# A decoder block on one core: the turn ahead of the query product, the first shared quad moved to the border of the expert halves

## Chip, cores and metric

The kernel runs on one core of a Trainium2 chip. The metric is device time in microseconds of one execution; less is better.

## The reference

A decoder layer with normalisation behind each sublayer, on 64 sequences of 64 tokens of 128 numbers (4096 tokens):

```
x = layernorm(x + mamba_like(x))                       # scan over each sequence, "mixer"
x = layernorm(x + cross_attention(ctx_1024, latents=x))# 16 heads of 64, keys from ctx and latents
x = layernorm(x + ffn(x))
# cross_attention: q = ln(x) Wq;  k, v = [ln(ctx), ln(x)] Wkv;  softmax(q k / 8) v Wout
# ffn: logits = x @ router_w.T + router_bias;  scores = softmax(logits);  top 4 of 32 experts, rescaled
#      h = silu(x gate_w[e].T) * (x up_w[e].T);  expert_out = h down_w[e].T   (all 128 wide)
#      out = sum_k score_k * expert_out[topk_k]  + (silu(x sgate_w.T) * (x sup_w.T)) @ sdown_w.T   (512 wide)
```

## The kernel before

Each engine has its own program, and semaphores order them. Behind the mixer stage comes attention in 16 batches `k` of four sequences, each in eight units (step `s` of a batch). A unit holds four pairs of heads of one sequence. `Wq` and `Wk` are multiplied into one matrix per head beforehand, as are `Wv` and `Wout`. In each step TensorE runs, in this order: the scores of the unit two steps on (`psS`, line 1082); the product of probabilities and values of the present unit (`O`, `psO`, line 1090); a piece of the query product of the next batch (`query`, bank `psQ`, line 941), whose first piece waits for the low part of the latents (`s_ll`, `lat_lo`); the turn, four transposes of the normalised probabilities `pnorm` of the next unit into `psT` (line 1116); in step 0 the transposes of the next keys (`kvtok`); and the projection (line 1054). ScalarE makes the exponentials (`probs`), copies query pieces (`qT`) and `oT_hi`. VectorE makes the row maxima (`nmx`), `oT_lo`, copies `psT` to `pT`, and then makes the reciprocal `rec`. GpSimd multiplies them into `pnorm` (VectorE itself does from batch 11 on, `BUSY`).

Finished tokens are routed while later batches run. The tokens form two halves of 16 tiles of 128. For the first half, batches 9 to 12 count the choices (`rank_all`, `rank_low`, `count`, `places`) and find each row's slot; GpSimd scatters the rows with 64 indirect DMAs (`scatter`, `some(n)` of them in each step of batches 11 to 15) into `xs_rows[0]`, sorted by expert and padded to 96 tiles. Behind the last batch comes a drain, written by hand: the last two pairs of tiles are finished and routed, the second half is counted, and GpSimd sends its 64 scatters.

The experts run in quads of four tiles, 24 quads for each half (`NQ` = 48 in all, `NS0 * NB` = 24). For quad `n`: SyncE loads the rows (`xj`), TensorE turns them (`turn_rows`), ScalarE copies (`copy_rows`), VectorE copies the weights of the four experts out of `w3` (`staged`, into `ws`), TensorE makes gate and up products (`gate_up`), ScalarE the silu (`gate`), VectorE their product (`hidT`), TensorE the down product (`down_rows`), ScalarE copies it (`copy_down`) and SyncE stores it to `y_rows`. `expert_steps` runs these in a software pipeline over steps `k`, each with four positions `u`. At the border (step `NS0 - 1`) the two turns of the second half's first quads wait for all scatters.

GpSimd gathers the results of the first half's tokens behind its scatters (64 indirect DMAs, `got`), and those of the second half when all quads are stored; VectorE weighs and adds them (`weigh`, `sums`). The shared expert (`turn`, `hidden`, `down`, `shared`) also works in quads `q` of four tiles, eight of them. Quad 0 stands in the drain, between the routing of the last tiles; quads 1 to 7 follow the experts. Its hidden rows lie where the experts' first weights go, so `staged` of quad 0 waits for `s_dp`.

Of the kernel before, what the change touches and what calls it, by code (L numbers as in the profile page):

```python
# [16 lines left out]
P = 128  # L17
# [17 lines left out]
GT = 16  # L35
# [623 lines left out]
def back_phase(nc, ctx, t, w, ctx_in, xall, xs_rows, y_rows, out, bank, sems, rest, base):  # L659
# [13 lines left out]
    FEW = 4  # L673
    BUSY = 11
# [78 lines left out]
    ws = [a.at(f"w_now{j}", [P, 3 * P], at) for j, at in enumerate(ws_at)]  # L753
    place = a.sb("place", [P, GT, E])
# [207 lines left out]
    def sync(sp):  # L962
# [15 lines left out]
        sp.wait_ge(s_Np, LAST)  # L978
# [42 lines left out]
    def tensor(pe):  # L1021
# [41 lines left out]
        def step(k, par, first=0):  # L1063
            prep, front, core, tail = active(k)
            for s in range(first, UNITS):
# [37 lines left out]

                n, p2, i, there = piece(k, par, s)
# [47 lines left out]
        def turn(q):  # L1152
            pe.wait_ge(s_x2c, 2 * q + 2)
            at_least(pe, s_xl, q)
            if q == 0:
                pe.wait_ge(s_q, LAST)
            if q == SH0:
                pe.wait_ge(s_x, NQ)
            for i in range(G4):
                last = pe.transpose(XT_[:, i * P:i * P + P], xall[:, G4 * q + i, :], t["ident"][:, :])  # L1160
            last.then_inc(s_xt, 1)

        def hidden(q, c):
            if c == 0:
                pe.wait_ge(s_xl, q + 1)
            if q == SH0 and c < 2:
                pe.wait_ge(s_hj, NQ)
# [16 lines left out]
        def turn_rows(k, u):  # L1184
            n, j, r, there = quad(k, u)
            if there:
                pe.wait_ge(s_ld[j], r * 16 + 16)
                at_least(pe, s_x, n - 1)
                if isinstance(n, int) and n == 0:
                    pe.wait_ge(s_xl, SH0)  # L1190
                if isinstance(n, int) and n == 1:
                    pe.wait_ge(s_sh, SH0)
                for i in range(G4):
                    last = pe.transpose(eX[j % 2][:, i * P:i * P + P], xj[j][:, i, :], t["ident"][:, :])
                last.then_inc(s_xp, 1)

        def gate_up(k, u):
            n, j, r, there = quad(k, u)
            if there:
                pe.wait_ge(s_x, n + 1)  # L1200
                pe.wait_ge(s_ws, n * G4 + G4)
                at_least(pe, s_hj, n - 1)
                for i in range(G4):
                    for dst, lo in ((eG, 0), (eU, P)):
                        last = pe.matmul(dst[j % 2][:, i * P:i * P + P], ws[j * G4 + i][:, lo:lo + P], x4[j % 2][:, i * P:i * P + P],  # L1205
# [3 lines left out]
        def down_rows(k, u):  # L1209
            n, j, r, there = quad(k, u)  # L1210
            if there:
                pe.wait_ge(s_hj, n + 1)
                at_least(pe, s_y, n - 1)
                if isinstance(n, int) and n == 0:
                    pe.wait_ge(s_ee, 2)
                if isinstance(n, int) and n == 1:
                    pe.wait_ge(s_pl, 6)
                for i in range(G4):
                    last = pe.matmul(eY[j % 2][:, i * P:i * P + P], hT[j % 2][:, i * P:i * P + P], ws[j * G4 + i][:, 2 * P:3 * P],  # L1219
# [22 lines left out]
        turn(0)  # L1242
# [12 lines left out]
        pe.wait_ge(s_ei, 6)  # L1255
        pe.wait_ge(s_incl, 2)
        pe.matmul(psN[0:1, P:2 * P], eidq[:, 1:2], t["ident"][:, :], start=True, stop=True).then_inc(s_ep, 1)

        pe.wait_ge(s_sg, 4 * SH0)
        pe.wait_ge(s_hs, 4 * SH0)  # L1260
        pe.wait_ge(s_wt, 96)
# [14 lines left out]
    def scalar(act):  # L1276
# [60 lines left out]
        def turn(q):  # L1337
            act.wait_ge(s_xt, q + 1)
            at_least(act, s_up, 4 * (q - 1))
            if q == SH0:  # L1340
                act.wait_ge(s_yp, NQ)
            act.activation(sxh[q % 2][:, :], XT_[:, :], ACT.Copy).then_inc(s_xh, 1)

        def hidden(q, c):
            act.wait_ge(s_gp, q * 4 + c + 1)
            at_least(act, s_hs, q * 4 + c - 1)
            if q == SH0 and c < 2:
                act.wait_ge(s_hj, NQ)
            act.activation(sgs[c % 2][:, :], TB[c % 2][:, :], ACT.Silu).then_inc(s_sg, 1)

        def copy_rows(k, u):
            n, j, r, there = quad(k, u)
            if there:
                act.wait_ge(s_xp, n + 1)
                if isinstance(n, int) and n < 2:
                    act.wait_ge(s_up, 4 * SH0)
                at_least(act, s_g, n - 1)
                act.activation(x4[j % 2][:, :], eX[j % 2][:, :], ACT.Copy).then_inc(s_x, 1)  # L1358

        def gate(k, u):  # L1360
            n, j, r, there = quad(k, u)
            if there:
                act.wait_ge(s_g, n + 1)
                if isinstance(n, int) and n < 2:
# [691 lines left out]
```

## Time and profile before

| | |
|---|---|
| median of 3 runs | 962.7 us (960.82 to 965.58) |
| the profiled execution | 964.89 us |
| its span, first to last instruction | 962.7 us |
| TensorE busy | 884.3 us, 92% |
| VectorE busy | 712.8 us, 74% |
| ScalarE busy | 609.5 us, 63% |
| GpSimd busy | 459.9 us, 48% |
| mean granted clock of TensorE | 0.98 |

The busy shares are means over stages of different kinds; the stages are the mixer (to about 180 us), attention (to 677), the drain (to 697), the experts (to 862), and the shared quads with the gathers (to the end).

### The profile page before, as it was taken

How to read it: one execution, taken by the hardware profiler on the slowest of the kernel's cores; microseconds unless marked ns; L12 is line 12 of the kernel's file. 1: busy time of each engine (PE TensorE's matmuls, PEld its weight loads, DVE VectorE, ACT ScalarE, POOL GpSimd, SP SyncE). 2: the span in 40 equal slices, each digit the busy share in tenths (PEclk: the TensorE clock that was granted, in tenths of full speed). 3: DMA queues.
4: the chain of work that ended last, by engine and by line, in shares of the span. 5: the costliest groups of instructions: out<-in, count | busy, mean ns of one | idle time of the engine just before them, and what ended most of it. 6: DMA issues, size and time to landing. Idle time of an engine off the chain costs nothing.

```text
span 962.7 us, 19660 instructions
## 1 busy us (share of the span) xinstructions
PE 884.3 (92%) x5992; PEld 746.7 (78%) x5992; DVE 712.8 (74%) x1732; ACT 609.5 (63%) x1807; POOL 459.9 (48%) x539
## 2 busy tenths in 40 slices
PE   6899998999999999999989999999799969999970
PEld 4566666788888888888877878887699969988770
DVE  3878998766677767777678888879786636886663
ACT  6757766687777777777756777766355535543324
POOL 3001004364344434444336664535277777767773
PEclk9999999999999999999999999999999989999995
DMA  9642300000000000000000150001657758861214
GB/s 287 237 182 98 120 1 12 12 12 8 5 13 11 11 0 11 11 12 12 2 12 12 32 173 23 27 26 34 185 161 214 214 151 218 220 179 48 53 46 117
DMA packets 86935, 77.07 MB, mean 80 GB/s; under 512 B 8785, under 2 KB 76753, under 8 KB 85969
## 3 DMA queue, kind: packets, MB, share of 16 engines
q1 hardware_dynamic: 78672, 59.43, 20.7%
q0 software_dynamic: 8192, 16.79, 6.4%
q8 instruction: 34, 0.56, 0.2%
q14 instruction: 37, 0.30, 0.1%
HBM read 38.44 MB, written 35.65 MB: 77 GB/s over the span
## 4 chain that ended last, share of the span: by engine, by line
PE 55%; DVE 12%; POOL 12%; issue 10%; ACT 9%; DMA 1%; DVEq 0%; SPq 0%; ACTq 0%; POOLq 0%
PE PA L1082 8%; PE PZ L1090 7%; POOL xs_rows L631 7%; PE PB L941 7%; PE PU L1054 6%; PE PB L1116 4%; ACT probs L1303 4%; POOL got L637 3%; PE PA L1205 2%; PE PZ L1205 2%; DVE nmx L1703 2%; PE PU L1219 2%; PE PA L372 2%; PE PB L341 2%; PE PZ L1173 2%
## 5 line engine op out<-in xcount | busy, mean ns | idle before, releaser
L1303 ACT ACTIVATE probs<-PA,nmx 128x128 f32<-128x128 f32 x512 | 181.5, 368 | 134.2 <-DVE nmx L1703 134.1
L1465 POOL TENSOR_TENSOR pnorm<-probs,rec 128x512 f32<-128x512 f32 x90 | 94.5, 1050 | 187.0 <-DVE rec L1742 186.9
L631 POOL DMA_INDIRECT xs_rows<-xall,rows x128 | 127.8, 998 | 43.7 <-issue 36.6
L637 POOL DMA_INDIRECT got<-y_rows,rows x128 | 127.7, 998 | 43.3 <-issue 37.5
L941 PE MATMUL PB<-lat_hi,m_parts 128*128 128x256 f32 x492 | 138.7, 344 | 4.6 <-DVE lat_lo L1691 4.3
L1082 PE MATMUL PA<-kvT,qT 128*128 128x128 f32 x1024 | 134.9, 274 | 0.0
L1090 PE MATMUL PZ<-pT,kvtok 128*128 128x512 f32 x256 | 131.9, 597 | 1.5 <-DVE pT L1722 1.4
L1722 DVE COPY pT<-PB 128x512 f32<-128x512 f32 x128 | 88.1, 688 | 55.1 <-PE PB L1116 54.6
L1082 PEld LDWEIGHTS PA<-kvT,qT 128*128 128x128 f32 x1024 | 125.1, 191 | 0.8 <-issue 0.5
L1054 PE MATMUL PU<-oT_hi,n_parts 128*128 128x256 f32 x512 | 122.6, 303 | 1.2 <-DVE oT_lo L1709 0.9
L941 PEld LDWEIGHTS PB<-lat_hi,m_parts 128*128 128x128 f32 x492 | 84.3, 189 | 32.7 <-issue 21.5
L1703 DVE TENSOR_REDUCE nmx<-PA 128x4 f32<-128x512 f32 x128 | 87.6, 685 | 26.7 <-PE PA L1082 25.3
L1303 ACT ACTIVATION_READ_ACCUMULATOR probs<-PA,nmx 128x1 f32 x512 | 104.7, 204 | 0.0
L1054 PEld LDWEIGHTS PU<-oT_hi,n_parts 128*128 128x128 f32 x512 | 87.8, 189 | 3.0 <-DVE oT_lo L1709 2.3
L1709 DVE TENSOR_TENSOR oT_lo<-PZ,oT_hi 128x512 fp32r<-128x512 f32 x127 | 86.4, 680 | 0.2 <-ACT oT_hi L1317 0.2
L1317 ACT ACTIVATE oT_hi<-PZ 128x512 fp32r<-128x512 f32 x128 | 79.2, 619 | 2.9 <-PE PZ L1090 2.9
L1116 PE MATMUL PB<-ident,pnorm 128*128 128x128 f32 x512 | 77.1, 273 | 3.0 <-POOL pnorm L1465 2.9
L1205 PE MATMUL PA<-x,w_now 128*128 128x128 f32 x384 | 75.9, 280 | 0.8 <-ACT x L1358 0.8
L1205 PE MATMUL PZ<-x,w_now 128*128 128x128 f32 x384 | 75.2, 278 | 0.0
L945 ACT ACTIVATE qT<-PB 128x512 f32<-128x512 f32 x123 | 75.0, 610 | 0.0
L1054 PE MATMUL PU<-oT_lo,n_parts 128*128 128x256 f32 x256 | 72.1, 282 | 0.0
L941 PE MATMUL PB<-lat_lo,m_parts 128*128 128x256 f32 x246 | 69.2, 281 | 0.0
(254 smaller groups left out, 1966.4 us busy)
## 6 DMA issues: line engine op xcount, KB each, us to landing
xs_rows<-zero_rows SPq DMA_DIRECT2D x24, 512.0 KB, 5.4
xj<-xs_rows SPq DMA_DIRECT2D x48, 256.0 KB
y_rows<-yj SPq DMA_DIRECT2D x48, 256.0 KB, 2.6
xin<-in_x_dram SPq DMA_DIRECT2D x8, 256.0 KB, 3.2
raw<-in_ctx_dram SPq DMA_DIRECT2D x32, 64.0 KB, 2.3
raw<-xall SPq DMA_DIRECT2D x32, 64.0 KB, 2.1
xs_rows<-xall,rows POOLq DMA_INDIRECT x128
w<-in_L_ffn_gate_w_dram SPq DMA_DIRECT2D x2, 1024.0 KB
```

What stands on the lines that cost most here:

```text
L631: pl.indirect_dma_start(xs_rows[g][:, :], bass.IndirectOffsetOnAxis(ap=rows[:, k, i:i + 1], axis=0), xall[:, i, :], None).then_inc(s_sc[g] ...
L637: pl.indirect_dma_start(got[:, i % GT * TOPK + k, :], None, y_rows[:, :], bass.IndirectOffsetOnAxis(ap=rows[:, k, i:i + 1], axis=0)).then_ ...
L941: last = pe.matmul(dst[:, j * AT:j * AT + AT], l, r, start=(m == 0), stop=(m == 2))
L1054: last = pe.matmul(psN[:, 0:AT], l, r, start=(hd + j == 0 and m == 0), stop=(hd + j == HEADS - 1 and m == 2))
L1082: last = pe.matmul(psS[u % 2][:, c * P:c * P + P], qT[g][:, b, 2 * c:2 * c + 2, :].rearrange("p h q -> p (h q)"), kvT[p2][:, b * P:b * P + ...
L1090: pe.matmul(psO[u % 2][:, :], kvtok[p2][:, u % AB, :], pt[u % 2][:, :], start=True, stop=True).then_inc(s_O, 1)
L1116: last = pe.transpose(psT[:, c * P:c * P + P], pn[u % 2][:, c, :], t["ident"][:, :])
L1205: last = pe.matmul(dst[j % 2][:, i * P:i * P + P], ws[j * G4 + i][:, lo:lo + P], x4[j % 2][:, i * P:i * P + P], start=True, stop=True)
L1303: act.activation(pr[u % 2][:, c, :], psS[u % 2][:, c * P:c * P + P], ACT.Exp, bias=nmx[u % 2][:, c:c + 1], accum_out=sm[u % 2][:, c:c + 1] ...
L1465: pl.tensor_tensor(pn[u % 2][:, :, :], pr[u % 2][:, :, :], rec[u % 2][:, :].rearrange("p (c o) -> p c o", o=1).broadcast_to([P, 4, P]), AL ...
L1703: dve.tensor_reduce(nmx[u % 2][:, :], psS[u % 2][:, :].rearrange("p (c m) -> p c m", m=P), AX.X, ALU.max, negate=True).then_inc(s_mx, 1)
L1722: dve.tensor_copy(pt[u % 2][:, :], psT[:, :]).then_inc(s_ptc, 1)
```

## The change

Four edits belong together. In every attention step TensorE runs the turn of the next unit ahead of the query piece instead of behind it. Shared quad 0 leaves the drain: its turn, hidden and down products with the ScalarE and VectorE work run in step `NS0 - 1` at position 3, between the last down product of the first half and the first turn of the second half; the weights of quad 24 are copied behind it. The counting of the second half moves from `psN` to `psT`, all of its first slots are made before the experts, and the other three sets one position later. The first quads start without shared banks: the rows of quads 0 to 4 all go through `psQ`, the downs of quads 0 to 2 through `psN`, the weights of quad 3 lie in a place of their own (`ws3`), and the weights of the first two quads are copied by ScalarE (`staged_first`). GpSimd sends two scatters instead of one at position 3, and SyncE no longer waits for the last projection before it loads the first rows.

```diff
@@ steady step of TensorE
-                n, p2, i, there = piece(k, par, s)
-                if there:
-                    ...
-                    query(pe, psQ, p2, i)
                 n, p2, u, there = unit(k, par, s + 1)
                 if there:
                     pe.wait_ge(s_pn, n + 1)
                     ...
                     last.then_inc(s_T, 1)
+                n, p2, i, there = piece(k, par, s)
+                if there:
+                    if i == 0:
+                        pe.wait_ge(s_ll, k + 2)
+                    at_least(pe, s_q, n)
+                    query(pe, psQ, p2, i)
@@ sync
-        sp.wait_ge(s_Np, LAST)
@@ where the first quads' weights, rows and downs lie
+    ws3 = [a.at(f"w_first{i}", [P, 3 * P], o_at + 1536 * i) for i in range(G4)]
+    def weights_at(n, j, i):
+        return (ws3[i] if isinstance(n, int) and n == NB - 1 else ws[j * G4 + i])[:, :]
+    def rows_bank(n, j):
+        return psQ if isinstance(n, int) and n < NB else eX[j % 2]
+    def down_bank(n, j):
+        return psN if isinstance(n, int) and n < NB - 1 else eY[j % 2]
@@ expert_step of TensorE
                 if len(turns) == 2:
                     down_rows(k, downs[0])
+                    turn(0)
+                    for c in range(4):
+                        hidden(0, c)
+                    down(0)
                 for v in turns:
                     turn_rows(k, v)
                 gate_up(k, products[0])
                 if len(turns) < 2:
                     down_rows(k, downs[0])
+                if isinstance(k, int) and (k, u) == (0, 1):
+                    pe.wait_ge(s_ei, 6)
+                    pe.wait_ge(s_incl, 2)
+                    pe.matmul(psT[0:1, P:2 * P], eidq[:, 1:2], t["ident"][:, :], start=True, stop=True).then_inc(s_ep, 1)
@@ drain of TensorE
         project(12)
         project(14)
-        turn(0)
         pe.wait_ge(s_res, AS)
         pe.wait_ge(s_ptc, LAST)
         finish(psT)
-        hidden(0, 0)
-        hidden(0, 1)
         route_x(AS + 1, None)
-        hidden(0, 2)
         route_l(AS + 1)
-        hidden(0, 3)
-        rank_all(1, psN)
+        rank_all(1, psT)
         rank_low(1)
-        down(0)
-        ...
-        pe.wait_ge(s_wt, 96)
         expert_steps(pe, expert_step)
@@ ScalarE
+        def staged_first(k, u):
+            n, j, r, there = quad(k, u)
+            if isinstance(n, int) and 0 <= n < FIRST_QUADS:
+                if n == 0:
+                    act.wait_ge(s_ee, 1)
+                    act.wait_ge(s_Np, LAST)
+                    act.wait_ge(s_wt, 96)
+                ...
+                for i in range(G4):
+                    act.activation(weights_at(n, j, i), dyn(w3, ids[i]), ACT.Copy).then_inc(s_ws, 1)
@@ GpSimd
-                    some((2, 2, 2, 1, 2, 2, 1, 0)[s])
+                    some((2, 2, 2, 2, 2, 2, 1, 0)[s])
+        pl.wait_ge(s_x2c, AS)
@@ expert_step of VectorE
             for u in range(NB):
-                staged(k, u + 2)
+                border = isinstance(k, int) and k == NS0 - 1 and u >= NB - 2
+                if border and u == NB - 1:
+                    turn(0)
+                    for c in range(4):
+                        hidden(0, c)
+                    shared(0)
+                    staged(k, u + 1)
+                if not (border and u == NB - 2):
+                    staged(k, u + 2)
-                if isinstance(k, int) and k == 0 and u:
-                    meet(u)
-                    pick_b(u)
-                    slots_b(u)
+                if isinstance(k, int) and (k, u) == (0, 1):
+                    expert_numbers(1, psT)
+                if isinstance(k, int) and k == 0 and u > 1:
+                    meet(u - 1)
+                    pick_b(u - 1)
+                    slots_b(u - 1)
+                if isinstance(k, int) and (k, u) == (0, 3):
+                    meet(3)
+                    pick_b(3)
+                    slots_b(3)
@@ drain of VectorE
-        turn(0)
         added(AS, psT)
-        hidden(0, 0)
         normed(AS)
-        hidden(0, 1)
-        hidden(0, 2)
         route_add(AS + 1)
-        hidden(0, 3)
-        count(1, psN)
+        count(1, psT)
         places_some(lower, 0, 0, FEW)
         slots_some(0, 0, FEW)
+        places_some(lower, 1, FEW, GT)
+        slots_some(1, FEW, GT)
         experts_of(1)
-        shared(0)
         expert_steps(dve, expert_step, EARLY)
```

The waits of the two borders move with the work: what guarded quad 0 of the experts against the shared quad now guards quad 24 (`NS0 * NB`).

## Rows read from the trace of the kernel before

**Rows 1.** Windows: start:end, length, busy us (instructions) by engine, clock, DMA share, GB/s

```profile
400.00:500.00 100.00, 95.47 (x685) 81.58 (x684) 72.22 (x188) 72.36 (x281) 40.64 (x49) 1.00 0.04 9
...
698.00:704.00 6.00, 5.20 (x34) 4.99 (x33) 5.53 (x15) 3.45 (x5) 4.92 (x4) 0.72 0.29 92
...
777.75:784.50 6.75, 0.01 (x1) 0.00 (x0) 0.05 (x1) 0.60 (x1) 3.93 (x5) 0.73 0.63 181
784.50:788.87 4.37, 4.37 (x24) 4.00 (x25) 0.00 (x0) 1.19 (x2) 3.46 (x4) 0.63 0.90 253
```

**Rows 2.** Timeline of TensorE: start, length; a unit with a product, one without

```profile
265.36 1.02 PE L1090 MATMUL PZ<-pT,kvtok 128*128 128x512 f32 x2
...
266.94 0.60 PE L1116 MATMUL PB<-ident,pnorm 128*128 128x128 f32 x4
...
656.76 1.02 PE L1090 MATMUL PZ<-pT,kvtok 128*128 128x512 f32 x2
657.62 0.60 PE L1116 MATMUL PB<-ident,pnorm 128*128 128x128 f32 x4
```

**Rows 3.** Waits over the span: us in total, times, longest

```profile
DVE pT L1722 <- PE PB L1116: 54.6, 83, 1.2
...
PE PB L941 <- DVE lat_lo L1691: 4.3, 12, 0.5
```

**Rows 4.** Timeline of VectorE, GpSimd and TensorE in the same batch

```profile
263.96 0.69 DVE L1722 COPY pT<-PB 128x512 f32<-128x512 f32 x1 [0.85 <-PE PB L1116]
...
264.89 0.17 DVE L1742 RECIPROCAL rec<-psum_row 128x4 f32<-128x4 f32 x1
...
269.11 1.04 POOL L1465 TENSOR_TENSOR pnorm<-probs,rec 128x512 f32<-128x512 f32 x1 [1.51 <-DVE rec L1742]
...
269.44 0.69 PE L941 MATMUL PB<-lat_hi,m_parts 128*128 128x256 f32 x1
```

**Rows 5.** Timeline of TensorE in the batches that count the first half

```profile
485.60 0.38 PE L1043 MATMUL PU<-mask,ones 128*128 128x512 bf16 x1 [1.38 <-DVE mask L1553]
...
495.02 0.63 PE L1126 MATMUL PU<-ident,kvtok 128*128 128x128 f32 x4 [1.48 <-DVE place L1642]
```

**Rows 6.** Timeline of the drain: TensorE, VectorE and GpSimd

```profile
681.79 0.44 PE L1060 MATMUL PB<-ident,resT 128*128 128x128 f32 x2
...
683.02 0.41 DVE L1666 TENSOR_TENSOR a_h<-PB,xall 128x256 f32<-128x256 f32 x1
...
688.76 0.22 DVE L1527 TENSOR_TENSOR logits<-PU,rbias 128x64 f32<-128x64 f32 x1
...
691.89 0.69 DVE L1569 COPY cnt<-PU 128x512 f32<-128x512 f32 x1
...
696.46 0.17 DVE L1619 CAST rows<-slotf 128x4 uint32<-128x4 f32 x1
...
700.45 0.54 DVE L1608 SCALAR_TENSOR_TENSOR incl<-base,incl 128x384 f32<-128x384 f32 x1
...
703.55 0.69 DVE L1841 TENSOR_TENSOR hidT<-silu,PZ 128x512 f32<-128x512 f32 x1 [0.34 <-ACT silu L1367]
...
696.91 0.95 POOL L631 DMA_INDIRECT xs_rows<-xall,rows  x1 [6.62 <-DVE rows L1619]
```

**Rows 7.** TensorE at the border; the chain that ended last behind the experts

```profile
784.50 1.97 PE L1194 MATMUL PB<-ident,xj 128*128 128x128 f32 x8 [6.75 <-DMA xj<-xs_rows]
...
860.80 1.17 PE PU L1219 x8
...
863.86 0.97 PE PA L1173 x3
...
876.20 3.57 PE PB L1181 x32
```

**Rows 8.** Timeline of GpSimd: the first gathers of either half

```profile
781.87 0.99 POOL L637 DMA_INDIRECT got<-y_rows,rows  x1 [1.71 <-DMA y_rows<-yj]
...
866.32 0.94 POOL L637 DMA_INDIRECT got<-y_rows,rows  x1 [3.17 <-DMA y_rows<-yj]
```

More of the change, by code:

```diff
@@ L673, in back_phase @@
     FEW = 4
+    FIRST_QUADS = 2
     BUSY = 11
@@ L1165, in hidden @@
                 pe.wait_ge(s_xl, q + 1)
-            if q == SH0 and c < 2:
-                pe.wait_ge(s_hj, NQ)
+            if q <= SH0 and c < 2:
+                pe.wait_ge(s_hj, (NS0 * NB, NQ)[q])
             xh, xl = sxh[q % 2][:, :], sxl[q % 2][:, :]
@@ L1187, in turn_rows @@
                 pe.wait_ge(s_ld[j], r * 16 + 16)
-                at_least(pe, s_x, n - 1)
+                at_least(pe, s_x, n if isinstance(n, int) and n <= NB else n - 1)
                 if isinstance(n, int) and n == 0:
+                    pe.wait_ge(s_q, LAST)
+                if isinstance(n, int) and n == NB + 1:
+                    pe.wait_ge(s_ee, 2)
+                if isinstance(n, int) and n == NS0 * NB:
                     pe.wait_ge(s_xl, SH0)
-                if isinstance(n, int) and n == 1:
+                if isinstance(n, int) and n == NS0 * NB + 1:
                     pe.wait_ge(s_sh, SH0)
                 for i in range(G4):
-                    last = pe.transpose(eX[j % 2][:, i * P:i * P + P], xj[j][:, i, :], t["ident"][:, :])
+                    last = pe.transpose(rows_bank(n, j)[:, i * P:i * P + P], xj[j][:, i, :], t["ident"][:, :])
                 last.then_inc(s_xp, 1)
@@ L1200, in gate_up @@
                 pe.wait_ge(s_x, n + 1)
+                if isinstance(n, int) and n == NS0 * NB:
+                    pe.wait_ge(s_sg, 4 * SH0)
+                    pe.wait_ge(s_hs, 4 * SH0)
                 pe.wait_ge(s_ws, n * G4 + G4)
@@ L1212, in down_rows @@
                 pe.wait_ge(s_hj, n + 1)
-                at_least(pe, s_y, n - 1)
+                at_least(pe, s_y, n if isinstance(n, int) and n < NB - 1 else n - 1)
                 if isinstance(n, int) and n == 0:
-                    pe.wait_ge(s_ee, 2)
-                if isinstance(n, int) and n == 1:
+                    pe.wait_ge(s_res, AS)
+                if isinstance(n, int) and n == NB - 1:
                     pe.wait_ge(s_pl, 6)
                 for i in range(G4):
-                    last = pe.matmul(eY[j % 2][:, i * P:i * P + P], hT[j % 2][:, i * P:i * P + P], ws[j * G4 + i][:, 2 * P:3 * P],
+                    last = pe.matmul(down_bank(n, j)[:, i * P:i * P + P], hT[j % 2][:, i * P:i * P + P], weights_at(n, j, i)[:, 2 * P:3 * P],
                                      start=True, stop=True)
@@ L1354, in copy_rows @@
                 act.wait_ge(s_xp, n + 1)
-                if isinstance(n, int) and n < 2:
+                if isinstance(n, int) and n == NS0 * NB:
                     act.wait_ge(s_up, 4 * SH0)
                 at_least(act, s_g, n - 1)
-                act.activation(x4[j % 2][:, :], eX[j % 2][:, :], ACT.Copy).then_inc(s_x, 1)
+                act.activation(x4[j % 2][:, :], rows_bank(n, j), ACT.Copy).then_inc(s_x, 1)
+        def staged_first(k, u):
[5 more added lines that the diff above has]
+                    act.wait_ge(s_wt, 96)
+                _, ids = nc.values_load_multi_w_load_instructions(
+                    eid[0:1, bass.ds(n * G4, G4)], engines=[mybir.EngineType.Activation], min_val=0, max_val=E - 1,
+                    skip_runtime_bounds_check_because="the router keeps them in 0 .. E-1")
+                for i in range(G4):
+                    act.activation(weights_at(n, j, i), dyn(w3, ids[i]), ACT.Copy).then_inc(s_ws, 1)
         def gate(k, u):
@@ L1363, in gate @@
                 act.wait_ge(s_g, n + 1)
-                if isinstance(n, int) and n < 2:
+                if isinstance(n, int) and n == NS0 * NB:
                     act.wait_ge(s_hs, 4 * SH0)
@@ L1823, in expert_step @@
             for u in range(NB):
-                staged(k, u + 2)
+                border = isinstance(k, int) and k == NS0 - 1 and u >= NB - 2
+                if border and u == NB - 1:
+                    turn(0)
+                    for c in range(4):
+                        hidden(0, c)
+                    shared(0)
+                    staged(k, u + 1)
+                if not (border and u == NB - 2):
+                    staged(k, u + 2)
                 if g is not None:
@@ L1851, in vector @@
         route_mask(AS)
-        turn(0)
         added(AS, psT)
```

53 lines of the change are left out of this document (17 added, 36 removed).

## The prediction

> **What bounds the kernel now.** First the page's busy shares: TensorE is busy 92% of the span, the next engine 74%. A share names no place, so next come the windows [rows 1]: in attention TensorE stands still 4.5 us of a hundred; at the border between the halves of the experts it does nothing for 6.75 us and then runs 4.37 us at a mean granted clock of 0.63. Then the timeline and the waits, stage by stage.
>
> In attention (185 to 680 us) TensorE sets the pace. Its gaps there sum to about 13 us. The waits name twelve stalls, 4.3 us in all, of the first query product of a batch for lat_lo [rows 3]; the timeline shows two of 1.38 and 1.48 us in the batch that counts the first half's routing [rows 5].
>
> From 697 us on two resources run side by side. GpSimd's 64 scatters of the second half run back to back from 696.91 to 780.2, its first 64 gathers from 781.87 to 863.15, and after a wait of 3.17 us for the last stored expert rows the other 64 start at 866.32; the span ends 962.7 - 866.3 = 96.4 us later [rows 6, 8]. TensorE is through with the first half at 777.75, waits for scattered rows until 784.50, and runs the second half, whose last store releases 866.32 [rows 7, 8]. So the end hangs on TensorE's start of the second half. GpSimd being early alone would only lengthen its wait of 3.17.
>
> **Part 1: the turn ahead of the query product.** First TensorE by itself. Before, a unit runs O, product, turn, projection. From O to turn it is 266.94 - 265.36 = 1.58 us, without a product 657.62 - 656.76 = 0.86 [rows 2]: the product costs its 0.72 and nothing else. Afterwards the turn comes 0.86 behind O and the product behind the turn. The same matmuls stand in line, with the same number of changes between exact and split operands, so I take 0. The trace has no product behind a turn; were such a change to cost or save 0.02 us, it would be 2 us either way over 104 units.
>
> What it releases: the product that waits for lat_lo has the turn (0.36 us of array time) in front. Each of the twelve stalls shrinks by the smaller of itself and 0.36: 3.8 of the 4.3 us [rows 3].
>
> What it risks: the turn waits for pnorm, and behind it on TensorE stand the product, the projection and the next scores. At 269.44 the product starts, while pnorm ends only at 269.11 + 1.04 = 270.15 [rows 4]: a turn put there would stall 0.7. In the eight units of that batch pnorm is too late for the new place by 0.44, 0.35, 0.36, 0.71 and 0.28 us in five, and early in three. But pnorm moves too. VectorE copies pT before it makes rec, and that copy waits for the turn: 0.85 us idle at 263.96, rec behind it at 264.89 [rows 4]; these waits sum to 54.6 us [rows 3]. With the turn 0.7 earlier, copy, rec, the route's one-hot and the next max come up to 0.7 earlier, and so two units on does pnorm. That covers the worst case just about. I take 0 for these stalls; if nothing moved, 0.77 in each of nine batches and some 1 us behind them, 8 us.
>
> In the counting batch mask and place, for which the two stalls of rows 5 wait, stand behind pT on VectorE. 0.8 earlier each takes 1.6 off 2.9. Against it: in the next batch a loop of GpSimd's pnorm and hit and VectorE's pick and rec sets the pace, and the turn waits for it; there the product no longer fills the wait, and its 0.7 [rows 2] is lost once, and once more at the very first turn, which waits for pnorm as well. Sum of part 1: -3.8 - 1.6 + 0.7 + 0.7 = -4.0 us. Bounds: -6.5 (every stall goes, the switch saves a little) and +6 (8 us of pnorm stalls, no gain in counting: -3.8 + 1.4 + 8 = 5.6).
>
> **Part 2: the drain.** Out go turn, hidden products and down of quad 0, with their ScalarE and VectorE work. VectorE carries the path. a_h starts 683.02, behind sx_lo; the transposes it reads start 681.79 and take 0.44, so 682.25: -0.8. The same steps as before then bring x2s to 684.8, its transposes 685.4, the copy 685.9 to 686.3, the router product 686.4 and logits 687.0; before, logits at 688.76 stood behind hidden products on TensorE and hsT on VectorE [rows 6]. A last hsT in front of cnt (691.89) goes as well: 690.0, -1.9. The first slots at 696.46 become 694.6, so the scatters start at 695.0 instead of 696.91. Places and slots of the rest (700.45 to 703.2, 2.8 us) and the experts' numbers (0.65) now run before the experts: 694.7 + 3.4 = 698.1 for the first hidT, against 703.55: -5.4 [rows 6]. The new wait of ScalarE for the expert weights holds up its copies of weights and rows and with them the first gate product; the weights are in at about 690, where the DMA share falls. A 384-column copy on ScalarE is not in the trace; 256 and 512 columns take 0.4 and 0.6 us, so eight take 3.3 to 4.8 us, done by 695, and the first gate product ends by 698 even at half clock: hidden behind VectorE, just. Loads of the first rows no longer wait for the last projection: on SyncE they follow the weights, early enough. The 65 places for 64 scatters in attention cost GpSimd 1.27 us a batch where it is busy 40.64 of 100 us [rows 1]: 0. Its wait for the copy into xall is over at 687: 0.
>
> VectorE then alternates weight copies (1.3 us), slots (1.5, two sets in one step) and hidT (0.6). Counted through, the eighth gate product starts at 717.1 instead of 722.8; from there 3.12 us a quad, and the first half ends at 772.1 instead of 777.75.
>
> **Part 3: quad 0 at the border.** The same work at 862 us gives its length: last down's end to first hidden product 863.86 - 861.97 = 1.9; four pairs 5.9; silu and hsT of the last 0.8; down 3.57 [rows 7]. 772.1 + 12.2 = 784.3. VectorE then adds into sh (0.7), and only behind it copies the weights of quad 24 (1.5), whose gate products run from 786.6 to 788.4. Before they ended at 788.87, since turns and products from 784.50 ran at a clock of 0.63 [rows 1]. The rows are there at 782.6 and no longer bind. Parts 2 and 3 are worth -0.5, less as much for a slower clock in the emptier drain: 0. The 5.6 us won at the start go into 12 us of work where 6.75 were idle and 1.4 lost to the clock. Bounds: -4 (TensorE starts when the rows are there, at full clock) and +3 (rival 3).
>
> The clock: behind the idle pieces of 690 to 698 the first quads ran at a mean of 0.72 [rows 1], one gate product taking 3.3 us instead of 1.8. The Trainium skill (TensorE: Matmul & The Clock Gate, Part 4: PE-mode transpose) says that transposes do not count as activity that lifts the clock, and the new drain has little else on TensorE. By that rule the first quads run at 1.2 GHz, which is rival 3; no row here separates transposes from other light work.
>
> **Sum.** The profiled execution took 964.89 us, 2.2 more than its span of 962.7; the median of the runs is 962.7. -4.0 + 0 on the span gives 958.7 for the median. About 0.5%, 4.8 us, is what a measurement can tell from no change.
>
> **Rivals.**
> 1. The turn stalls on pnorm and the kernel is slower. For it: pnorm is late for the new place in five of eight units [rows 4]; against it: the copy ahead of rec moves along. It decides from 0.3 us a batch (4.0 over 13). At its full price, +5.6: 968.3. Chance 0.12.
> 2. The border pays. If the clock holds and VectorE is a little quicker than I count, the second half starts with the rows, 2 to 4 us earlier: about 955.5. For it: GpSimd is 1.9 ahead; against: 12.2 us of quad 0 stand in line. Chance 0.22.
> 3. The first quads run cold, or ScalarE's copies come late. A quad at half clock is 2.7 us more, and quad 24 and 866.32 move with it: 961.4. For it: the 0.72; against: VectorE is the slower one until 714. Chance 0.14.
> 4. The reorder does nothing, because the stall for lat_lo only moves to another wait: 962.7. Chance 0.12.
> The forecast itself, 956.5 to 961: 0.40.
>
> Rival 2 and the lower third of the forecast lie below 957.9: 0.36 faster. Two thirds of rival 1 lie above 967.5: 0.08 slower. The range 953.5 to 964.5 leaves out most of rival 1 and the tail of rival 2, together 0.17.
>
> **What the profile after would show.** No stall for lat_lo over 0.1 us; VectorE's waits for the turn down from 54.6 to under 15 us; pnorm waits at the turn under 5 us in all; the last projection near 677. Measured from there: scatters 1.9 earlier, first hidT 5.4 earlier, quad 24 no earlier than before, GpSimd without a wait ahead of its first gathers and with 6 to 7 us ahead of the last 64. I am wrong if pnorm stalls repeat in every batch, if a unit with a product takes over 3.62 us, or if quad 24 moves by over 2 us against the end of attention.

## The result and the profile after

The changed kernel takes 951.9 us (median of 4 runs, 951.23 to 953.02), the kernel before beside it 964.1 (960.82 to 965.58): ratio 0.9881, interval 0.9856 to 0.9907, so it is faster by 1.2%. Timed once more beside other kernels it gave 0.9883 (0.9868 to 0.9899). By the first ratio that is 11.5 us (9.0 to 13.9); the forecast was 4, and the time lies below its range.

First the two traces are cut at the same three marks: S, the scores of attention's second unit (177.60 before, 178.02 now); F, the transposes that end attention (672.26 now, 681.79 in [rows 6]); G, the first of the last 64 gathers (856.69, against 866.32 in [rows 8]). S to F shrank from 504.2 to 494.2 us, F to G from 184.5 to 184.4, G to the end from 96.4 to 94.2. So nearly all of it comes out of attention, and drain and border together gave nothing up to G.

The waits over the whole span of the changed kernel (us in total, times, longest):

```profile
DVE nmx L1729 <- PE PA L1095: 51.6, 62, 1.5
```

and from section 5 of its page (busy us, mean ns | idle before, releaser):

```profile
L1748 DVE COPY pT<-PB 128x512 f32<-128x512 f32 x128 | 87.7, 685 | 10.9 <-PE PB L1122 9.7
L1122 PE MATMUL PB<-ident,pnorm 128*128 128x128 f32 x512 | 78.2, 275 | 5.1 <-POOL pnorm L1490 4.9
```

VectorE now waits for scores (51.6 us, where it was 25.3), that is, for TensorE's pace; its wait for the turn fell from 54.6 [rows 3] to 9.7, TensorE waits 4.9 us for pnorm in all (2.9 before), and its wait for lat_lo is gone. One unit of attention in the changed kernel, TensorE and then VectorE; the unit of a batch that used to wait for lat_lo:

```profile
278.02 1.02 PE L1103 MATMUL PZ<-pT,kvtok 128*128 128x512 f32 x2
278.88 0.60 PE L1122 MATMUL PB<-ident,pnorm 128*128 128x128 f32 x4
279.24 0.36 PE L955 MATMUL PB<-lat_hi,m_parts 128*128 128x256 f32 x1
```

```profile
278.41 0.42 DVE L1717 TENSOR_TENSOR lat_lo<-PU,lat_hi 128x256 fp32r<-128x256 f32 x1 [1.54 <-ACT kvT L1335]
```

and the same unit before, TensorE and VectorE:

```profile
276.64 1.02 PE L1090 MATMUL PZ<-pT,kvtok 128*128 128x512 f32 x2
278.02 0.38 PE L941 MATMUL PB<-lat_hi,m_parts 128*128 128x256 f32 x1 [0.36 <-DVE lat_lo L1691]
```

```profile
277.47 0.42 DVE L1691 TENSOR_TENSOR lat_lo<-PU,lat_hi 128x256 fp32r<-128x256 f32 x1 [1.54 <-ACT kvT L1322]
```

Before, lat_lo ends 277.89 - 276.64 = 1.25 us behind O's start; now 278.83 - 278.02 = 0.81. It is 0.44 earlier, and the product is wanted 0.36 later: the stall vanishes. Unit lengths (O to O), mean over batches 3 to 8: this unit fell from 4.22 to 3.62 us, which is the length of a plain unit; the next one grew from 3.83 to 3.91, the third fell from 4.06 to 4.01, the rest stayed.

The windows of the changed kernel: 100 us of attention, then the drain in steps of 5 us from F, then the first products of quad 24 (columns as in [rows 1]):

```profile
400.00:500.00 100.00, 98.21 (x713) 84.23 (x712) 75.83 (x202) 74.77 (x288) 40.78 (x50) 1.00 0.04 9
672.26:677.26 5.00, 1.52 (x6) 0.89 (x7) 2.19 (x8) 0.69 (x2) 0.89 (x2) 0.80 1.01 288
677.26:682.26 5.00, 2.45 (x10) 1.39 (x9) 3.32 (x13) 1.52 (x5) 0.00 (x0) 0.50 1.12 281
682.26:687.26 5.00, 3.96 (x20) 3.91 (x20) 4.52 (x14) 4.39 (x9) 0.60 (x1) 0.50 0.29 79
687.26:692.26 5.00, 5.00 (x39) 5.00 (x39) 4.36 (x14) 2.45 (x5) 3.78 (x5) 0.83 0.17 52
...
777.94:779.94 2.00, 2.00 (x18) 2.00 (x19) 0.98 (x3) 0.00 (x0) 1.70 (x2) 1.00 0.60 162
```

TensorE stands still 1.8 us of a hundred in attention, not 4.5. In the drain its granted clock is at the lower level (0.50, 1.2 GHz) for 10 us; at the border it is now 1.00, where [rows 1] have 0.63. The drain and the border, timelines of ScalarE, TensorE, VectorE and GpSimd:

```profile
680.99 1.76 ACT L1384 ACTIVATE w_now<-w 128x384 f32 x4 [1.99 <-DMA w<-in_L_ffn_down_w_dram]
```

```profile
675.71 0.69 PE L1041 MATMUL PU<-ident,x2s 128*128 128x128 f32 x2 [3.00 <-DVE x2s L1709]
...
680.48 0.59 PE L1056 MATMUL PB<-mask,ones 128*128 128x512 bf16 x1 [2.55 <-DVE mask L1579]
...
684.26 0.64 PE L1223 MATMUL PA<-x,w_now 128*128 128x128 f32 x2
...
764.77 0.50 PE L1184 MATMUL PA<-sx_hi,sgT_hi 128*128 128x512 f32 x1 [1.46 <-DVE sx_lo L1796]
...
777.94 0.46 PE L1223 MATMUL PA<-x,w_now 128*128 128x128 f32 x2 [1.10 <-DVE w_now L1841]
```

```profile
681.10 0.69 DVE L1595 COPY cnt<-PB 128x512 f32<-128x512 f32 x1 [0.77 <-PE PB L1056]
...
685.67 0.17 DVE L1645 CAST rows<-slotf 128x4 uint32<-128x4 f32 x1
...
688.99 0.68 DVE L1876 TENSOR_TENSOR hidT<-silu,PZ 128x512 f32<-128x512 f32 x1
```

```profile
686.65 1.03 POOL L631 DMA_INDIRECT xs_rows<-xall,rows  x1 [11.64 <-DVE rows L1645]
...
768.90 0.99 POOL L637 DMA_INDIRECT got<-y_rows,rows  x1 [0.30 <-issue]
...
856.69 0.94 POOL L637 DMA_INDIRECT got<-y_rows,rows  x1 [6.37 <-DMA y_rows<-yj]
```

From F, the first hidT comes at 16.7 us and not at 21.8, the scatters at 14.4 and not at 15.1, quad 24's first product at 105.7 and not at 104.5. GpSimd waits for nothing ahead of its first gathers and 6.37 us ahead of the last 64.

### The profile page after: what moved, and what is told of

Read it like the earlier page. It is cut to its first block, busy times and chain, and to the rows that moved or that the text cites. A ratio compares the mean times of both kernels' runs of the same rounds, so it can differ in the third digit from the quotient of the medians.

```text
span 950.9 us, 19660 instructions
## 1 busy us (share of the span) xinstructions
PE 882.0 (93%) x5992; PEld 743.4 (78%) x5992; DVE 709.1 (75%) x1724; ACT 612.4 (64%) x1813; POOL 457.0 (48%) x539
## 4 chain that ended last, share of the span: by engine, by line
PE 73%; DVE 8%; POOL 6%; issue 6%; ACT 4%; DMA 2%; SPq 1%; DVEq 0%; ACTq 0%; POOLq 0%
PE PA L1095 10%; PE PZ L1103 10%; PE PU L1067 8%; PE PB L955 8%; PE PB L1122 5%; PE PA L1223 4%; PE PZ L1223 4%; PE PU L1237 4%; POOL got L637 3%; PE PB L341 2%; PE PB L1209 2%; PE PA L372 2%; PE PB L1192 2%; PE PA L1184 2%; PE PZ L279 2%
## 5 line engine op out<-in xcount | busy, mean ns | idle before, releaser
L1729 DVE TENSOR_REDUCE nmx<-PA 128x4 f32<-128x512 f32 x128 | 88.0, 688 | 52.2 <-PE PA L1095 51.6
L955 PE MATMUL PB<-lat_hi,m_parts 128*128 128x256 f32 x492 | 117.9, 302 | 0.0
L1067 PE MATMUL PU<-oT_hi,n_parts 128*128 128x256 f32 x512 | 114.2, 286 | 0.2 <-DVE oT_lo L1735 0.2
L1122 PEld LDWEIGHTS PB<-ident,pnorm 128*128 128x128 f32 x512 | 61.9, 143 | 53.0 <-issue 30.7
```

Of the source, the lines that this page charges most:

```text
L955: last = pe.matmul(dst[:, j * AT:j * AT + AT], l, r, start=(m == 0), stop=(m == 2))
L1067: last = pe.matmul(psN[:, 0:AT], l, r, start=(hd + j == 0 and m == 0), stop=(hd + j == HEADS - 1 and m == 2))
L1729: dve.tensor_reduce(nmx[u % 2][:, :], psS[u % 2][:, :].rearrange("p (c m) -> p c m", m=P), AX.X, ALU.max, negate=True).then_inc(s_mx, 1)
```

## The experiments

Marks of every profiled execution, one for each kernel, in us: S to F (attention), F to quad 24's first product, F to G, G to the end of the span. Kernels of one name with "again" are the same code.

| kernel | ratio to before, interval | S to F | F to quad 24 | F to G | G to end |
|---|---|---|---|---|---|
| before | | 504.2 | 104.5 | 184.5 | 96.4 |
| changed | 0.9881 (0.9856, 0.9907) | 494.2 | 105.7 | 184.4 | 94.2 |
| changed, again | 0.9883 (0.9868, 0.9899) | 495.8 | 105.2 | 185.1 | 94.5 |
| turn alone | 0.9899 (0.9883, 0.9914) | 494.3 | 104.8 | 185.8 | 95.4 |
| drain and border alone | 0.9977 (0.9966, 0.9988) | 504.1 | 104.7 | 183.5 | 94.4 |
| turn ahead in step 1 | 0.9953 (0.9940, 0.9966) | 501.2 | 104.1 | 183.8 | 95.4 |
| in all but step 1 | 0.9916 (0.9904, 0.9929) | 496.9 | 104.4 | 184.7 | 95.3 |
| in step 7 (one run) | | 503.2 | 104.0 | 184.7 | 95.5 |
| in step 0 (one run) | | 505.7 | 104.2 | 185.0 | 95.7 |
| thin quad 0 | 0.9874 (0.9848, 0.9900) | 495.8 | 105.1 | 185.2 | 94.4 |
| warm drain | 0.9854 (0.9841, 0.9868) | 495.8 | 103.9 | 182.6 | 94.5 |
| weights back on VectorE | 0.9961 (0.9947, 0.9974) | 495.8 | 111.9 | 190.6 | 95.8 |
| variant 1 | 0.9856 (0.9830, 0.9883) | 494.2 | 104.4 | 183.1 | 95.9 |
| variant 2 | 0.9857 (0.9830, 0.9884) | 494.3 | 103.1 | 182.0 | 95.6 |
| variant 3 | 0.9861 (0.9837, 0.9885) | 494.3 | 102.0 | 180.9 | 95.6 |
| variant 4 | 0.9846 (0.9829, 0.9862) | 493.1 | 101.3 | 180.3 | 95.5 |
| variant 4, again | 0.9845 (0.9827, 0.9862) | 493.6 | 101.2 | 181.4 | 95.7 |
| variant 5 | 0.9850 (0.9829, 0.9871) | 493.5 | 101.9 | 181.1 | 95.6 |

### The two halves of the change

One kernel is the old one with the turn's block put ahead of the product's; the other is the changed one with that undone.

```diff
-    query(...)
     turn of unit s + 1
+    query(...)
```

> The kernel before with the turn ahead of the query product in every step of attention; drain and experts as before. Theory M (the gain is the reorder's: VectorE gets the turned probabilities about 0.7 us earlier, so that its next steps, lat_lo among them, come earlier too): the last transposes of attention start near 672.3, 9.5 us earlier than before, the rest of the span keeps its length, ratio about 0.990. Rival R (the reorder is worth only the cover of the stalls, some 4 us, and the drain's shorter chain the rest): 677.8, ratio 0.996.

> The changed kernel with the query product put back ahead of the turn; drain and border as changed. Theory M: attention ends at 681.8 as before, from there to the first gather of the last 64 it is 184.4 us as in both kernels, span within 1 us of before, ratio 0.999 to 1.001; what the tail of the changed kernel was shorter by, 2.2 us, is scatter among executions. Rival R: 5 us less than before, ratio 0.995.

Measured: 0.9899, some 9.7 us, from the reorder, and 0.9977, 2.2 us (1.2 to 3.3), from drain and border. Their sum, 11.9, agrees with the change's 11.5 within the intervals. Theory M holds for the reorder: attention is 9.9 us shorter. It falls for the other half, which isn't nothing. In the traces F to the end took 280.9 us before and 278.6 in the changed kernel, 277.9 with drain and border alone. Half of that difference is one gather in the tail, on which more below.

In the kernel with the turn alone TensorE waits for rows of quad 24 longer than before (6.75 us, [rows 7]), and its granted clock from 776.64 to 780.90 is 0.51, the lower level:

```profile
774.17 1.11 PE L1195 MATMUL PB<-ident,xj 128*128 128x128 f32 x4 [9.05 <-DMA xj<-xs_rows]
...
776.64 0.64 PE L1206 MATMUL PA<-x,w_now 128*128 128x128 f32 x2
```

### Which turn frees the product

```diff
+    if s == 1:            # or s != 1, s == 7, s == 0
+        turned()
     query(...)
+    if not (s == 1):
+        turned()
```

> The kernel before with the turn ahead of the product only in step 1, the step whose product waits for lat_lo; the other seven steps of a batch as before. Both theories: the turn fills part of the wait. lat_lo arrives as late as before, so that each of some 13 stalls shrinks by 0.36: 4.7 us, attention ends near 677.2, ratio 0.995. Should lat_lo not depend on the other turns, the stall is gone as in the changed kernel, 0.6 a batch and 7.3 us in all: 674.5, ratio 0.9925.

> The kernel before with the turn ahead of the product in all steps but step 1. Theory M: lat_lo comes 0.44 us earlier against O, since VectorE's max and copies no longer stand behind the later turn: 12 stalls shrink by 0.44, 5.3 us, the counting batch gives 2.1, the batches from 11 on 2.7, first turn and GpSimd's loop cost 1.9: attention ends near 673.6, ratio 0.9915. Rival R: nothing here covers a stall, so only the counting batch gives 1.6 and the first turns take 1.4: 681.5, ratio 1.000.

> The kernel before with the turn ahead of the product in step 7 alone, the step before the one in which lat_hi and lat_lo are made. Theory M2 (VectorE waits for that turn, its next max is 0.4 us late, ScalarE's exponentials and with them lat_hi and kvT behind it): the unit with the lat_lo stall falls from 4.22 to 3.78 us, as it did with the turn ahead in all steps but 1. Rival: only the turn of step 0, which stands ahead of lat_lo on VectorE itself, matters, and the unit stays at 4.22.

> The same with step 0 alone. Theory M2: 4.22 stays, since by lat_lo's time VectorE has long done that turn's copy. Rival: 3.78.

The unit with the lat_lo stall, mean over batches 3 to 8: 4.22 us before, 3.86 with the turn ahead in step 1, 3.78 with it ahead everywhere else, 3.79 in step 7 alone, 4.20 in step 0 alone, 3.62 everywhere. Theory M2 holds, and there are two effects. The turn fills 0.36 of the stall, as forecast. And the turn of step 7 frees VectorE earlier, so that what follows on its way comes earlier too: counted from O's start in the same batch, with step 7 alone against before, the max starts at -3.74 and not -3.31, lat_hi at -0.60 and not -0.18, kvT at -0.34 and not 0.09, lat_lo at 0.40 and not 0.83. In the changed kernel they start at -3.75, -0.61, -0.35 and 0.39. Each alone leaves a rest, both reach the floor: 0.60 a unit. The unit with the turn ahead in all steps but 1 (O, then product, then turn):

```profile
278.61 1.02 PE L1090 MATMUL PZ<-pT,kvtok 128*128 128x512 f32 x2
279.56 0.38 PE L941 MATMUL PB<-lat_hi,m_parts 128*128 128x256 f32 x1
...
280.37 0.60 PE L1110 MATMUL PB<-ident,pnorm 128*128 128x128 f32 x4
```

The product starts 0.95 behind O's start and not 1.38. Step 1 alone saves 3.0 us and not 4.7, as the next unit grows by 0.11. All but step 1 saves 7.3; without a fall of the clock at its start (below) I estimate 8.8. Step 0 alone makes attention 1.5 us longer, about what the same fall of the clock costs.

Step 7 alone is my first rival made real. Its turn goes ahead while the others stay, so that pnorm does not move along; the turn stalls and its unit grows from 3.61 to 4.08 us. Its timeline, and its waits over the span (2.9 us in 4 waits before):

```profile
269.02 1.02 PE L1090 MATMUL PZ<-pT,kvtok 128*128 128x512 f32 x2
270.25 0.66 PE L1110 MATMUL PB<-ident,pnorm 128*128 128x128 f32 x4 [0.20 <-POOL pnorm L1472]
```

```profile
PE PB L1110 <- POOL pnorm L1472: 4.6, 10, 1.4
```

The turn starts 1.23 behind O's start and not 0.86. Moved in every step, the same turn leaves its unit at 3.62.

### What quad 0 costs at the border, and what it buys

```diff
+    terms = (...)[:1 if q == 0 else 3]
-    for c in range(4):
+    for c in range(1 if q == 0 else 4):
```

> The changed kernel, but the shared quad at the border does one of its three hidden terms and one of its four down terms, so its output lacks that part. It tells what the quad costs there. Theory A (TensorE stands in line with the quad and nothing else binds): the block shrinks by 5.5 us and so does the span. Theory B, mine (the scattered rows bind soon after): quad 24's first gate product comes 103.2 us after the last transposes of attention instead of 105.7, 2.5 us earlier, and no more. Theory C: TensorE then stands still as in the kernel before, its clock falls, and of the 2.5 some 1.5 come back by the hidden product of quad 24: 1 us.

Measured: 0.9874 (0.9848 to 0.9900), not to be told from the changed kernel's 0.9881 and 0.9883. The block did shrink, but TensorE then waits for rows, its granted clock falls, and it runs most of quad 24 at the lower level, 1.2 GHz (0.63 on average from 778.46 to 782.50):

```profile
774.87 1.12 PE L1210 MATMUL PB<-ident,xj 128*128 128x128 f32 x4 [4.18 <-DMA xj<-xs_rows]
777.55 1.12 PE L1210 MATMUL PB<-ident,xj 128*128 128x128 f32 x4 [1.56 <-DMA xj<-xs_rows]
778.46 0.64 PE L1224 MATMUL PA<-x,w_now 128*128 128x128 f32 x2
```

The first product comes at 105.1 from F, 0.6 earlier than in the changed kernel, and quad 24's hidT at 109.2, 0.8 later. Theory C's mechanism holds, with nothing left of its 1 us, and B's 103.2 was too early by 1.9, since quad 25's rows came late and its turn stands ahead of quad 24's products. In this execution quad 0 costs nothing at the border, because it lies where TensorE would wait and lose its clock. That does not hold of each: two of the six executions took 949.7 and 949.9 us at a mean clock of 0.974, four took 952.6 to 954.8 at 0.969, and the trace is of one of the four. So quad 0 may cost some 2 us where the clock stays up; no trace here shows such an execution.

### What the drain passes on

```diff
+    filler(6)       # six idle products ahead of x2's transposes
     route_x(AS + 1, None)
     route_l(AS + 1)
+    filler(5)       # five ahead of the count
```

> The changed kernel with eleven idle products (ident by resT, 256 columns, into a bank that is free) where TensorE waits in the drain, six ahead of x2's transposes and five ahead of the count. If light work there is why the first quads run at 1.2 GHz, quad 0's products take 1.8 us and not 3.4 and the first hidT comes up to 1.6 us earlier. Theory A (mine: VectorE's slots and weight copies set the pace until quad 7): the eighth hidT is at most 0.5 us earlier and so is the span. Theory B: the 1.6 us reach the border and the end.

```diff
-    FIRST_QUADS = 2
+    FIRST_QUADS = 0
```

> The changed kernel with the expert weights of the first two quads copied by VectorE, as in the kernel before, and not by ScalarE. Eight copies of 0.33 us are 2.6 us more on VectorE, which sets the pace up to quad 7: the first hidT is 1.3 us later, the eighth 2.6, and quad 24, which TensorE reaches in line, 2 us later. Rival (ScalarE's part earns nothing, since the scattered rows bind at the border): no difference in the time.

Both of my sizes were wrong. The warm drain gives 0.9854 against 0.9883 of the changed kernel timed beside it, 2.8 us (949.4 to 951.1 us against 951.8 to 953.6). Its windows from F on:

```profile
672.01:677.01 5.00, 4.11 (x21) 3.21 (x22) 2.17 (x8) 0.69 (x2) 0.90 (x2) 1.00 1.01 292
677.01:682.01 5.00, 3.27 (x15) 2.17 (x15) 4.17 (x14) 1.68 (x5) 0.00 (x0) 1.00 1.10 274
682.01:687.01 5.00, 4.04 (x37) 4.07 (x38) 4.52 (x14) 4.97 (x10) 1.19 (x2) 1.00 0.24 66
```

The clock stays at its upper level; the first scatter comes 0.9 us earlier from F, the first hidT 0.8, the eighth 1.1, quad 24 1.4 and G 2.5 against the changed kernel run beside it. So theory B is nearer: what is won reaches the border. The first hidT gains 0.8 of the products' 1.6 because in the changed kernel it starts at 688.99 right behind VectorE's slots and experts' numbers, with no wait for the products. By the rule that the prediction drew on (the Trainium skill, TensorE: Matmul & The Clock Gate, Part 4: PE-mode transpose), transposes don't count as activity that lifts the clock; the trace agrees in so far as plain products in the same gaps keep it at 1.00. It doesn't show the rule, since the products also fill idle time, and no run separates transposes from standing idle.

With the weights back on VectorE the kernel is 7.5 us slower than the changed one. TensorE's first product then waits for them, since VectorE gets to them only behind all the slots and the experts' numbers:

```profile
691.88 0.77 PE L1223 MATMUL PA<-x,w_now 128*128 128x128 f32 x2 [7.08 <-DVE w_now L1842]
```

```profile
690.34 2.66 DVE L1842 COPY w_now<-w 128x384 f32 x8 [0.72 <-issue]
```

The first is TensorE's row, the second VectorE's. ScalarE copied them from 680.99 on (above). The 6.7 us show up at the first hidT (23.4 from F, not 16.7), at quad 24 (111.9, not 105.2) and at G (5.5). Nothing on the way absorbs them, because TensorE now stands in line from its first product on: from 720 to 760 it is busy in 40.0 of 40 us.

### Variants that take the border's stalls out

Variant 1 gives quad 0's hidden rows a room of their own, so that quad 24's weights no longer wait for its down product. Variant 2 does the same for its split rows, and moves its turn ahead of quad 23's products and its first hidden pair ahead of quad 23's down. Variants 3 and 4 put the product ahead of the turn in one step; variant 5 is variant 4 with the warm drain.

```diff
+    hsT_first = a.at("hsT_first", [P, 4, MT], t["m_at"] + 8192)
-    if isinstance(n, int) and n == NS0 * NB:
-        dve.wait_ge(s_dp, SH0)
@@ variant 2, expert_step of TensorE
+    if len(turns) == 0:
+        turn(0)
     gate_up(k, products[0])
     ...
+    if len(turns) == 0:
+        hidden(0, 0)
@@ variant 3; variant 4: (0, 0)
+    first_turn = isinstance(k, int) and (k, s) == (-1, 7)
```

> The changed kernel with quad 0's hidden rows in a room of their own, so that VectorE copies quad 24's weights two steps earlier and not behind the sum into sh. In the changed kernel the gate products wait 1.10 us for them. Mine: that stall goes, quad 24 starts 1.1 us earlier, the span is 1 us shorter. Rival: ScalarE's copy of quad 24's rows, which ends at 777.47 against 777.94, binds next and only 0.5 us comes.

> The kernel of the first variant, and also sx of quad 0 in a room of its own: its turn stands ahead of quad 23's products and its first hidden pair ahead of quad 23's down. In the changed kernel TensorE waits 0.52 us for hidT and 1.46 us for sx_lo there. Mine: with the 1.1 of the weights some 3 us, of which the scattered rows allow 2.5: quad 24's products start 103.2 us after the last transposes of attention, ratio to before about 0.0026 below that of the changed kernel. Rival: the stalls only move to the second hidden pair and to the rows, and 1 us comes as in the first variant.

> The kernel of the second variant, and in the very first step the product stays ahead of the turn. In the changed kernel the first turn waits 2.09 us for pnorm with nothing to do. Mine: the product fills 0.72 of it, attention ends 0.7 us earlier, the rest as in the second variant. Rival: the 0.72 returns at the next stall of the first batch, no difference.

> The changed kernel once more, beside the next three and with as many rounds. Attention takes 494.3 us from its first scores to its last transposes, as in every run with the turn ahead; ratio 0.988. From the last transposes to the first gather of the last 64 it was 184.4 (changed), 183.5 (drain and border alone); I expect 183 to 185, so that differences of 1 us in one execution tell nothing there.

> The second variant (weights of quad 24 and the shared quad's turn and first pair ahead) and the product ahead of the turn in the first step of the first batch, where the stall of 2.09 us for pnorm really stands; the third variant had it one step too early. Mine: attention 0.7 us shorter, 493.6, border as in the second variant, ratio to before 3 us below that of the changed kernel in the same call. Rival: GpSimd's pnorm of the next unit is late too and takes the 0.7 back.

> The fourth variant with the eleven idle products in the drain. In the changed kernel they moved the scatters 0.9 us and the first hidT 0.8 us forward and the end 2 to 3 us. Theory A, mine: with the shared quad's stalls gone quad 24 starts with its rows, so only the scatters' 0.9 us count: 1 us less than the fourth variant, ratio 0.9835. Theory B: the whole 2 to 3 us come again, ratio 0.982.

> The fourth variant once more, beside the fifth: ratio 0.9846, attention 493.1 us from first scores to last transposes, with no fall of the granted clock at its start.

Up to G the traces bear out variants 1 and 2: quad 24 1.3 and 2.6 us earlier from F than in the changed kernel, G 1.3 and 2.4. Behind G both lose 1.4 to 1.7 of it again, so that from F to the end variant 1 takes 279.0 us and variant 2 277.5, against 278.6. In the times they can't be told from the changed kernel (0.9856 and 0.9857, with intervals wider than the difference). Variant 3 left attention at 494.3: it had the wrong step. Variant 4, in the right step, has 493.1 and 493.6, 0.7 to 1.2 less, and the lowest ratio: 0.9846, timed beside the changed kernel's 0.9883, and 0.9845 when repeated, 3.6 us under the changed kernel. The ratios of all other variants and of the warm drain lie within its interval (0.9829 to 0.9862), so no order among them is shown. Its waits at the border are down to these (TensorE, quad 21 to quad 25):

```profile
PE PB L1203 <- DVE hsT_first L1820: 0.8, 1, 0.8
PE PB L1220 <- DMA xj<-xs_rows: 0.6, 2, 0.4
```

Variant 5 adds nothing to it that can be seen (0.9850 beside 0.9845; 948.3 to 949.5 us beside 948.2 to 949.3), though its scatters start 0.6 to 0.8 us earlier: TensorE waits 1.6 us for rows, not 0.2 to 0.6. Theory B is out, and theory A's 1 us did not come.

Once the shared quad's stalls are gone, the rows bind: in all five traces of variants 2 to 5 quad 24's first product comes 6.6 to 6.7 us behind the start of the last scatter. What decides is then how long the 64 scatters take, and that differs. The eighth took 2.4 us in variants 2 and 5 and in the changed kernel's repeat, 1.5 in the changed kernel and variants 1 and 3, and 0.96 in variant 4 and its repeat. Variant 5, and variant 4 again:

```profile
693.00 2.37 POOL L631 DMA_INDIRECT xs_rows<-xall,rows  x1 [0.30 <-issue]
```

```profile
693.80 0.96 POOL L631 DMA_INDIRECT xs_rows<-xall,rows  x1 [0.30 <-issue]
```

So variant 5's scatters start earlier from F and end later (the last starts at 95.3, not at 94.7), and the drain's microseconds are lost there, not absorbed by TensorE. The same scatter is why variant 3's quad 24 starts 1.1 us earlier than variant 2's with the same code there. Why it is long at times stays open.

## Why the prediction was wrong

**What bounds the kernel**: right. TensorE set the pace in attention, and its start of the second half set the end: G comes 78.7 to 81.0 us behind quad 24's first product in every trace.

**The reorder itself, 0**: right. A plain unit takes 3.62 us in either order.

**The stalls for lat_lo, -3.8**: the term that failed, with -7.25. Two things were wrong in it. The size: the waits' 4.3 us [rows 3] count only idle time behind the modelled end of O. In the batch shown that is 0.36, while O's array time of 0.86 [rows 2] ended at 277.50, and 278.02 - 277.50 = 0.52 went by; the unit was 0.60 longer than a plain one. The mechanism: I let each stall shrink by the 0.36 that the turn covers and held lat_lo's own time fixed, although the part on pnorm says that VectorE's copies come up to 0.7 us earlier. I applied this to pnorm alone. lat_lo is at the end of the same chain and came 0.44 earlier. The runs with the turn ahead in step 1 (cover, 0.36) and in step 7 (arrival, 0.43) separate the two.

**The stalls for pnorm, 0**: right, for the reason given. With one turn moved alone they appear; with all moved they don't.

**The counting batch, -1.6**: -2.1. Three stalls shrink by 0.71 each, not two by 0.8.

**GpSimd's loop and the first turn, +1.4**: +1.9 (1.3 at the start and 0.6 in batch 10).

**Not foreseen**: in the batches from 11 on, other units waited for the same VectorE and give 2.7 more. All other units together take 0.2 back, of which those that follow the freed ones grow by 0.7 and the third ones shrink by 0.6. Sum: -7.25 - 2.1 + 1.9 - 2.7 + 0.2 = -9.95, against 9.95 measured and 4.0 forecast. The bound of -6.5 was too narrow for the same reason.

**The drain**: first hidT 5.4 us earlier from F: 5.0. Scatters 1.9 earlier: 0.7, as clock and transposes were slow (x2's transposes 0.69 us, not 0.44) and GpSimd started 0.98 behind the first slots, not 0.45. ScalarE's eight copies took 3.5 us inside the forecast's 3.3 to 4.8 and were done by 684.9. I had called them hidden; they are hidden, but VectorE's way would have cost 7 us, which I had not priced. The eighth hidT was 4.3 earlier where I counted the eighth gate product 5.7 earlier. TensorE was nevertheless through with the first half 5.5 us earlier from F (90.4 and not 96.0), close to the 5.6 counted.

**Quad 0 at the border, drain and border together 0**: right in the trace up to G (-0.1; the quad with its waits took 12.5 us, 12.2 counted, and the wait for quad 24's weights added to it), with quad 24's first product at 105.7 us from F in place of 104.5 and its hidT at 108.4 in place of 107.9. The run of that half alone measured -2.2 (-1.2 to -3.3), inside the bounds of -4 and +3 but not nothing. The clock at the border, whose loss I counted as 1.4 us before, varied: from its first product to its hidT quad 24 took 3.4 to 4.5 us in the runs with the old border, 2.6 to 2.7 in the new one unless the quad was thin.

**Rivals.** 1 (pnorm): did not happen. 2 (the border pays): not in its way. Quad 24 started 1.2 us later from F, not 2 to 4 earlier; the 2.2 us of that half came behind it, one of them by a gather in the tail (below). 3 (first quads cold): happened, quad 0's products took 3.4 us, and warming the drain is worth 2.8 us; in the changed kernel the earlier start of the first quads covered it. 4 (the reorder does nothing): the opposite.

**Checks that I had named**: no lat_lo stall, pT waits under 15 (9.7), pnorm waits under 5 (4.9), 6 to 7 us ahead of the last 64 gathers (6.37): all as said. The last projection near 677 was the one that told of the miss: F moved to 672.26.

## What to carry to other kernels

When an edit releases a second engine earlier, follow everything behind that release to each of its ends, and price each stall there by the earlier arrival as well as by the cover; a bound that holds the arrivals fixed is no bound. Take a stall's size from a unit with it against a unit without it, not from the waits alone. Work moved into a wait is free only while that wait is there, and it can be worth more than its time, as here, where it kept TensorE's clock up; once TensorE stands in line, each microsecond won ahead of it counts until the next transfer binds. One profiled execution is no measure of a microsecond where transfers bind: compare the length of the transfers too.

## What the runs showed of the hardware

The first turn of attention waits 2.08 us in the new order. In 6 of 11 profiled executions with that stall TensorE's granted clock fell behind it, and the first unit (O to O) took 9.0 to 9.1 us and not 7.5; in the other 5 the same stall left it at 1.00. The changed kernel once more, in windows of 4 us:

```profile
180.00:184.00 4.00, 1.92 (x9) 1.57 (x9) 2.45 (x4) 3.62 (x15) 1.98 (x1) 0.82 0.01 4
184.00:188.00 4.00, 4.00 (x29) 4.00 (x29) 0.69 (x3) 1.85 (x4) 1.04 (x1) 0.75 0.00 0
```

That is why S to F is 494.3 or 495.8 for one code. With the product in the gap (variant 4) the stall is 0.80 us and the clock stayed up in all three profiles of variants 4 and 5; with the product ahead as before (0.81 us) it did so in all four.

One gather of the last 64, the 117th to 119th of 128 in the records, takes some 2.85 us in the kernel before and in twelve other profiles, and 1.8 in the changed kernel, its repeat, and the runs with drain and border alone, thin quad 0 and warm drain. GpSimd with the turn alone, and in the changed kernel:

```profile
926.07 2.85 POOL L637 DMA_INDIRECT got<-y_rows,rows  x1 [0.30 <-issue]
```

```profile
926.48 1.80 POOL L637 DMA_INDIRECT got<-y_rows,rows  x1 [0.30 <-issue]
```

It is worth 1.1 us. It seems to follow the code, as both repeats have the length of their first, and not the drain, since the weights back on VectorE and all five variants have the long one. Its cause stays open. So about half of the 2.2 us of drain and border is this gather; the rest, 1 us, is of the size by which F to G differs among executions (183.8 to 185.8 with the old drain).
